# Windowed attention in half steps: two score groups as a pair, with one maximum and one exponential each

### What is the reference?

```python
def _layernorm(x, axis=-1, eps=1e-05): ...
def windowed_attention(q, k, v, window_size):      # q, k, v: (B * NH, S, D) = (128, 256, 8), window_size 64
    bh, S, D = q.shape
    scale = float(D) ** (-0.5)
    w2, w4 = (window_size // 2, window_size // 4)
    out = jnp.zeros_like(q)
    for i in range(0, S, w2):
        start = max(0, i - w4)
        end = min(S, i + window_size - w4)
        qw = q[:, start:end] * scale
        kw = k[:, start:end]
        vw = v[:, start:end]
        attn = jax.nn.softmax(jnp.einsum('bqd,bkd->bqk', qw, kw), axis=-1)
        wo = jnp.einsum('bqk,bkd->bqd', attn, vw)
        # out[start:end] = wo, blended with the window before over the part that they share
        ...
    return out
...
x = L0_attn_hidden_states                          # (8, 256, 128)
h = _layernorm(x, axis=-1) * (1 + ca) + sa         # ca, sa, ga, cb, sb, gb: from silu(c) @ wmod
x = x + ga * _L0_attn_ref(h, ...)                  # LN, q/k/v, windowed attention, projection, LN, gelu MLP
h = _layernorm(x, axis=-1) * (1 + cb) + sb
x = x + gb * _L0_ffn_ref(h, ...)                   # 8 experts, silu(x @ Wg) * (x @ Wu) @ Wd, weighted by a router
return x
```

### Which lines change?

Two groups of the same windows, one of each row half, become a pair: their matmuls alternate between the row halves, and a pair fills two neighbouring PSUM banks. One reduction takes the maxima of both banks and one activation their exponentials. Before, the two banks of `scores_a` (and of `scores_b`) were used by turns; now one pair of banks is used again and again. A step becomes two half steps. The transposes of the maxima stand at the head of a half step and write to the bank of the turned sums, and the rows that they become are first read in the half step behind it. The turn, the division and the gather of the odd windows and the output projection move to the next step. Normalisations, transposes and projections of later sequences change their places in the queues, and a step holds six `keep_busy` matmuls where it held nine. Copies of maxima, the bf16 parts of queries and keys, and several semaphores get two or three instances. Runs of four or more removed lines, which stand in the kernel above, are left out of the diff, as are the prologue and the new order of GpSimd's list.

```diff
--- before.py
+++ after.py
-        parts = sb("parts", [P, 3, 2, LINE], BF16)
         nm = sb("nm", [P, 8, H2])
         mp = sb("mp", [P, 2, 2, 2, H2], BF16)
-        mt = sb("mt", [4 * H2, S], BF16)
-        prob = [sb(f"prob{i}", [P, H2, 2, WIN]) for i in range(2)]
+        mt = [sb(f"mt{i}", [4 * H2, S], BF16) for i in range(2)]
+        prob = sb("prob", [P, 2, H2, 2, WIN])
...
-        bk = [ctx.enter_context(nc.psum_tensor(f"bank{i}", [P, 512], F32)) for i in range(8)]
-        psa, psb, (psv, pst), (w0b, w1b) = bk[0:2], bk[2:4], bk[4:6], bk[6:8]
+        psa, psb = [ctx.enter_context(nc.psum_tensor(f"pair{i}", [P, 2, 512], F32)) for i in range(2)]
+        bk = [pair[:, i, :] for pair in (psa, psb) for i in range(2)]
+        bk += [ctx.enter_context(nc.psum_tensor(f"bank{i}", [P, 512], F32)) for i in range(4, 8)]
+        (psv, pst), (w0b, w1b) = bk[4:6], bk[6:8]
...
-        mrow_ready = sem("mrow_ready")
+        mrow_ready = [sem(f"mrow_ready{i}") for i in range(2)]
...
             write_parts(1)
+            read_stacks(1)
             write_mrow(0, 0)
-            read_stacks(1)
+            write_parts(2)
...
             def step(b):
                 write_mrow(b, 1)
-                if b == 0:
-                    write_parts(2)
-                elif b + 2 < B:
+                if b + 2 < B:
                     read_stacks(b + 2)
                 if b + 1 < B:
                     write_mrow(b + 1, 0)
-                if b == 0:
-                    read_stacks(2)
                 if b + 3 < B:
                     write_parts(b + 3)
...
-            def spans(g):
-
-                eo, par, sel = g // 4, g // 2 % 2, g % 2
-                return par, [(half, 32 * (4 * sel + 2 * half + eo)) for half in range(2)]
-
-            def scores_a(b, g):
-
-                pe.wait_ge(stack_ready, after(stack_ready, 96 * (b + 1)))
-                if g == 0:
-                    pe.wait_ge(mt_ready, after(mt_ready, 2 * b))
-                else:
-                    pe.wait_ge(max_done, after(max_done, 8 * b + g - 1))
-                par, halves = spans(g)
-                eo, n = g // 4, b % DEEP
-                rows_ = slice(64 * par, 64 * par + ROWS)
+            def spans(eo, sel):
+
+                return [(half, 32 * (4 * sel + 2 * half + eo)) for half in range(2)]
+
+            def scores_a(b, pair):
+
+                if pair == 0:
+                    pe.wait_ge(stack_ready[b % DEEP], after(stack_ready[b % DEEP], 96 * (b // DEEP + 1)))
+                pe.wait_ge(max_done, after(max_done, 4 * b + pair))
+                eo, sel, n = pair // 2, pair % 2, b % DEEP
                 for h2 in range(H2):
-                    for half, at in halves:
-                        m = pe.matmul(psa[g % 2][WIN * half:WIN * half + WIN, WIN * h2:WIN * h2 + WIN],
-                                      qst[n][eo][rows_, h2, at:at + WIN], kst[n][rows_, h2, at:at + WIN],
-                                      start=True, stop=True)
-                m.then_inc(a_done, 1)
-
-            def scores_b(b, g):
-
-                pe.wait_ge(mrow_ready, after(mrow_ready, 128 * b + 64 * (g // 4 + 1)))
-                if g:
-                    pe.wait_ge(exp_done, after(exp_done, 8 * b + g - 1))
-                par, halves = spans(g)
-                bank, eo, n = psb[g % 2], g // 4, b % DEEP
-                rows_ = slice(64 * par, 64 * par + MROWS)
+                    for half, at in spans(eo, sel):
+                        for par in range(2):
+                            rows_ = slice(64 * par, 64 * par + ROWS)
+                            m = pe.matmul(psa[WIN * half:WIN * half + WIN, par, WIN * h2:WIN * h2 + WIN],
+                                          qst[n][eo][rows_, h2, at:at + WIN], kst[n][rows_, h2, at:at + WIN],
+                                          start=True, stop=True)
+                            if h2 == H2 - 1 and half == 1:
+                                m.then_inc(a_done, 1)
+
+            def scores_b(b, pair):
+
+                eo, sel, n = pair // 2, pair % 2, b % DEEP
+                if sel == 0:
+                    pe.wait_ge(mrow_ready[eo], after(mrow_ready[eo], 64 * (b + 1)))
+                pe.wait_ge(exp_done, after(exp_done, 4 * b + pair))
                 for h2 in range(H2):
-                    for half, at in halves:
-                        m = pe.matmul(bank[WIN * half:WIN * half + WIN, WIN * h2:WIN * h2 + WIN],
-                                      kst[n][rows_, h2, at:at + WIN], qst[n][eo][rows_, h2, at:at + WIN],
-                                      start=True, stop=True)
-                m.then_inc(b_done, 1)
-
-            def transpose_m(b, hf, bank):
+                    for half, at in spans(eo, sel):
+                        for par in range(2):
+                            rows_ = slice(64 * par, 64 * par + MROWS)
+                            m = pe.matmul(psb[WIN * half:WIN * half + WIN, par, WIN * h2:WIN * h2 + WIN],
+                                          kst[n][rows_, h2, at:at + WIN], qst[n][eo][rows_, h2, at:at + WIN],
+                                          start=True, stop=True)
+                            if h2 == H2 - 1 and half == 1:
+                                m.then_inc(b_done, 1)
+
+            def transpose_m(b, hf):
+
                 pe.wait_ge(mp_step, after(mp_step, 4 * b + 2 * hf + 2))
+                pe.wait_ge(norm_step, after(norm_step, 3 * (2 * b + hf - 2)))
                 for sel in range(2):
-                    m = pe.transpose(bank[0:32, 64 * sel:64 * sel + 64].bitcast(BF16),
+                    m = pe.transpose(pst[0:32, 64 * sel:64 * sel + 64].bitcast(BF16),
                                      mp[:, sel].rearrange("p c a h -> p (c a h)"), idb[:])
                 m.then_inc(mt_done, 1)
 
-            def probs_v(b, gp):
-                n = b % 2
-                pe.wait_ge(exp_done, after(exp_done, 8 * b + 2 * gp + 2))
-                pe.wait_ge(v_ready, after(v_ready, 4 * (b + 1)))
-                eo, par = gp // 2, gp % 2
-                if par == 0:
+            def probs_v(b, pair):
+                eo, sel, n = pair // 2, pair % 2, b % 2
+                pe.wait_ge(exp_done, after(exp_done, 4 * b + pair + 1))
+                if pair == 0:
+                    pe.wait_ge(v_ready, after(v_ready, 4 * (b + 1)))
+                if sel == 0:
                     pe.wait_ge(pvs_ready, after(pvs_ready, 2 * b + eo))
-                for hg in range(2):
-                    for sel in range(2):
+                for par in range(2):
+                    for hg in range(2):
                         for ct in range(4):
                             h2, at = 4 * hg + ct, S * par + P * hg + WIN * sel
                             m = pe.matmul(psv[32 * ct:32 * ct + 32, at:at + WIN],
-                                          vb[n][:, eo, H2 * par + h2, sel, :, :], prob[par][:, h2, sel, :],
+                                          vb[n][:, eo, H2 * par + h2, sel, :, :], prob[:, par, h2, sel, :],
                                           start=True, stop=True)
                 m.then_inc(pv_done, 1)
 
             def turn_sums(b, eo):
 
                 pe.wait_ge(pvs_ready, after(pvs_ready, 2 * b + eo + 1))
-                pe.wait_ge(norm_step, after(norm_step, 3 * (2 * b + eo)))
+                pe.wait_ge(mt_ready, after(mt_ready, min(2 * b + eo + 3, 2 * B)))
...
+            def half_step(b, eo):
+
+                ahead, prep, later = b + 1 < B, b + 3 < B, b + 4 < B
+                if eo == 0:
+                    transpose_m(b, 1)
+                elif ahead:
+                    transpose_m(b + 1, 0)
+                scores_b(b, 2 * eo)
+                if ahead:
+                    scores_a(b + 1, 2 * eo)
+                if eo == 0:
+                    if prep:
+                        pe.wait_ge(att_ready, after(att_ready, b - 1))
+                        project_qk(b + 3)
+                    if not ahead:
+                        turn_tokens(0)
+                    if b:
+                        turn_sums(b - 1, 1)
+                else:
                     if ahead:
...
+                        if prep:
+                            pe.wait_ge(qk_ready, after(qk_ready, 4 * (b + 4)))
+                        project_v(b + 1, 0)
+                        project_v(b + 1, 1)
+                    if b:
+                        project_out(b - 1)
+                    if not ahead:
+                        turn_tokens(1)
+                    turn_sums(b, 0)
+                if b or eo:
+                    keep_busy(3)
+                probs_v(b, 2 * eo)
+                scores_b(b, 2 * eo + 1)
+                if ahead:
+                    scores_a(b + 1, 2 * eo + 1)
+                if eo == 0:
+                    if b:
+                        if prep:
+                            pe.wait_ge(qk_ready, after(qk_ready, 4 * (b + 4)))
+                        gather_context(b - 1)
+                elif later:
```

(204 more changed lines are left out.)

62 lines of the change are left out of this document (13 added, 49 removed).

### Where does the old version spend its time?

The page is one execution under the profiler, slowest core; times in us unless marked ns, Lnnn a source line. Parts: engine busy times, 40 slices in busy tenths (PEclk is TensorE's granted clock), DMA queues, the critical chain, the costliest instruction groups (busy, mean ns, idle before and its releaser), DMA issues.

```text
span 338.9 us, 10357 instructions
## 1 busy us (share of the span) xinstructions
PE 284.3 (84%) x4168; PEld 223.3 (66%) x4168; DVE 224.2 (66%) x634; ACT 141.1 (42%) x282; POOL 75.3 (22%) x116
## 2 busy tenths in 40 slices
PE   4865479599897988969998899887899989999992
PEld 2323356387775766747876787565697779778992
DVE  7554764466758376452645626498857898798986
ACT  1343136328354462734226235654536216624220
POOL 5453240311403141000101010215540024003020
PEclk9775558859789796995558557999989999999999
DMA  6107752377617365271710340000000000101011
GB/s 183 43 0 202 167 120 47 106 164 174 172 35 177 92 122 150 52 186 35 142 22 6 120 143 3 0 2 0 0 2 1 0 2 0 32 2 31 2 32 32
DMA packets 21902, 23.71 MB, mean 70 GB/s; under 512 B 3296, under 2 KB 18528, under 8 KB 21856
## 3 DMA queue, kind: packets, MB, share of 16 engines
q1 hardware_dynamic: 21856, 23.06, 27.2%
HBM read 14.67 MB, written 8.13 MB: 67 GB/s over the span
## 4 chain that ended last, share of the span: by engine, by line
PE 47%; DVE 17%; issue 9%; SPq 8%; DMA 8%; ACT 7%; POOL 2%; ACTq 0%; DVEq 0%; POOLq 0%
PE bank L655 6%; SPq L285 5%; PE bank L407 5%; PE bank L450 4%; DMA qst<-mt 4%; PE bank L371 4%; PE bank L430 3%; PE bank L392 3%; DVE xh L1032 3%; PE bank L440 3%; PE bank L637 3%; PE bank L639 3%; PE bank L638 3%; DVE acc L1371 2%; DMA vmsk<-in_vmask 2%
## 5 line engine op out<-in xcount | busy, mean ns | idle before, releaser
L1073 DVE TENSOR_REDUCE nm<-bank 128x8 f32<-128x512 f32 x64 | 43.6, 688 | 28.3 <-PE bank L392 28.2
L878 POOL TENSOR_TENSOR rs<-ve,mhalf 128x2 f32<-128x2 f32 (+1 forms) x24 | 19.4, 810 | 137.4 <-DVE ve L1029 130.6
L740 ACT ACTIVATE prob<-bank 128x512 f32<-128x512 f32 x64 | 36.6, 600 | 29.1 <-PE bank L407 28.6
L392 PE MATMUL bank<-kst,qst 48*64 48x64 bf16 x1024 | 32.5, 213 | 6.4 <-issue 4.3
L830 ACT ACTIVATE sg<-bank 128x512 f32<-128x512 f32 x32 | 18.9, 601 | 43.5 <-PE bank L639 42.0
L655 PEld LDWEIGHTS bank<-wds,hh 128*128 128x128 f32 x256 | 32.3, 191 | 7.0 <-issue 5.4
L655 PE MATMUL bank<-wds,hh 128*128 128x128 f32 x256 | 33.7, 277 | 2.8 <-DVE acc L1371 2.3
L392 PEld LDWEIGHTS bank<-kst,qst 48*64 48x64 bf16 x1024 | 25.4, 125 | 16.0 <-issue 13.3
L407 PE MATMUL bank<-qst,kst 50*64 50x64 bf16 x1024 | 31.0, 213 | 3.9 <-DMA qst<-mt 3.5
L430 PE MATMUL bank<-prob,vb 128*32 128x64 f32 x1024 | 27.8, 258 | 7.6 <-issue 4.7
L1371 DVE SCALAR_TENSOR_TENSOR acc<-bank,rt,acc 128x128 f32<-128x128 f32 x112 | 32.6, 341 | 1.2
(11 more groups left out here) (140 smaller groups left out, 498.8 us busy)
## 6 DMA issues: line engine op xcount, KB each, us to landing
qst<-stack_scratch SPq DMA_DIRECT2D x32, 216.0 KB, 4.8
stack_scratch<-parts SPq DMA_DIRECT2D x16, 216.0 KB, 2.5
kst<-stack_scratch SPq DMA_DIRECT2D x16, 216.0 KB, 5.0
stack_scratch<-parts SPq DMA_DIRECT2D x16, 144.0 KB, 2.4
stack_scratch<-parts SPq DMA_DIRECT2D x16, 72.0 KB, 2.1
qst<-mt SPq DMA_DIRECT2D x64, 4.0 KB
out_x<-fin SPq DMA_DIRECT2D x4, 256.0 KB, 2.3
xs<-in_x SPq DMA_DIRECT2D x1, 896.0 KB, 7.2
```

Of the source, the lines that this page charges most:

```text
L392: m = pe.matmul(psa[g % 2][WIN * half:WIN * half + WIN, WIN * h2:WIN * h2 + WIN], qst[n][eo][rows_, h2, at:at + WIN], kst[n][rows_, h2, at ...
L740: act.activation(prob[g // 2 % 2][:, :, g % 2, :], psb[g % 2][:].rearrange("p (h q) -> p h q", h=H2), ACT.Exp).then_inc(exp_done, 1)
L1073: dve.tensor_reduce(nm[:, g, :], psa[g % 2][:].rearrange("p (h k) -> p h k", h=H2), AX_X, ALU.max, negate=True).then_inc(max_done, 1)
```

### How long did it take before?

| what | us |
|---|---|
| time, median of 3 runs (lowest, highest) | 341.01 (338.57, 344.02) |
| profiled execution, its own time | 340.69 |
| its span | 338.9 |
| TensorE busy (PE) | 284.3 (84%) |
| VectorE busy (DVE) | 224.2 (66%) |
| ScalarE busy (ACT) | 141.1 (42%) |
| GpSimd busy (POOL) | 75.3 (22%) |

### Faster or slower?

The edit saved 8.1% of the run time.

The changed kernel takes 312.21 us (median of 4 runs, 310.18 to 314.43) against 342.44 us of the kernel before, measured beside it (median of 4, 338.57 to 344.02). An execution more than 1.5% longer than the shortest of its kernel counts as slow, and every ratio in this text is one of fast executions alone, every median one of all of them. That ratio is 0.919, with a 95% interval of 0.907 to 0.931. The profiled execution spans 310.5 us, 28.4 us less than the 338.9 us of before. Busy time of TensorE fell from 284.3 to 243.5 us, of VectorE from 224.2 to 219.7 us, of ScalarE from 141.1 to 138.9 us. The mean granted clock of TensorE is 0.89 where it was 0.83.

The account below looks back on a forecast made before the run. It took a step to be bound by a chain of two trips and a tail, afterwards by one trip per half step and TensorE's work. Steps of 16.3 instead of 20.5 us, over six and a half, save 25 us: 316 us, 301 to 337.

Parts of the forecast that it names:

- The chain of a step: Attention loop before the change: two trips of the maxima (one 5.3 us, one alike) and a 5.1 us tail fill 20.5 us.
- The length of the new step: Attention loop after the change: a step takes about 16.3 us instead of 20.5.
- six and a half steps: Whole kernel: the saving counts some six and a half steps' worth, as start and end overlap less; 25 us go.
- TensorE's work: TensorE in a step: 14.5 to 15 us after the change, from some 17.5 us, by shared fill and three fewer fillers.
- The time in which it waits: In a new step: 1.5 us for waits on single-buffered maxima and exponentials and for queues shifted into each other.
- one trip with its transpose and copy: In a half step: a lower bound of about 6.3 us, beside TensorE's work.
- Little work saved: VectorE and ScalarE, per step: eight maxima of 688 ns and exponentials of 600 ns become four each of perhaps 1.25 and 1.1 us.
- The other side: Whole kernel: one buffer serialises work, TensorE idles more, its clock falls; step 21.3 us, kernel 347 us; chance of slower 0.11.

### Why was the prediction right, and where its terms were off?

The main cause of the gain is the new order: the end of a step (turn of the sums, division, gather, output projection; its tail) no longer stands ahead of the transpose of the odd windows' maxima and of what hangs on that. With the transpose put back behind gather and projection, and everything else as changed, two runs took 330.3 and 337.5 us, where the changed kernel takes 312.2. A step, from one sequence's first exponential to the next one's, lasted 20.9 us in it from the second on, against 17.5 us in the changed kernel; the first step, which has no tail before it, lasted 17.2 us. In steps at like clock (0.86 to 0.91) the means are 19.8 us in the kernel before, 17.4 us in the changed one and 19.8 us with the order put back, although TensorE was busy for less of them in the last (13.4 us a step) than in the first (16.9 us).

Point by point:

- **The chain of a step.** The prediction read from the trace that a step of 20.5 us is bound by two trips of the maxima through small transfers (about 5.3 us each) and by a tail of 5.1 us, end to end. That is true of the step that was read, and of few others. In the seven steps from projection to projection of the kernel before, the tail is always on the chain of waits, both trips are in two of them (116 to 137 and 178 to 197 us), and neither is in two others (96 to 116 and 137 to 157 us), which took 19.9 and 20.2 us all the same. TensorE waited for a trip for only 3.5 us between 60 and 205 us; after the change it waited for none between 60 and 180 us. What stands on the chain from 137 to 157 us is TensorE's own work, exponentials, a stall for which the trace shows no cause, and the tail, from its turn (L440) on:

```profile
144.11 0.98 ACT prob L740 x2
...
148.80 2.47 issue
...
152.31 0.67 PE bank L440 x4
...
154.11 2.08 PE bank L450 x8
```

- **The length of the new step.** Forecast was a step of 16.3 us instead of 20.5; measured are 17.4 us instead of 19.8. The step gave 2.4 us where 4.2 were forecast, and the seven steps 16.9 us.
- **Why the total came near all the same.** The sum counted six and a half steps, since start and end would gain less (and six and a half times 4.2 is 27.3, not the 25 that it took off). Start and end gained more: the first exponential starts 5.6 us earlier, the last sequence takes 9.6 us instead of 17.2, at a clock of 1.00 instead of 0.55, and what follows takes 1.7 us more. These 11.5 of 28.4 us were not foreseen, and no run tried them alone. The range of 301 to 337 us held the time, but that the forecast of 316 us lies only 4 us from the 312.2 is to that extent luck.
- **Two terms in the sum of the step were mis-sized.** TensorE's work was put at 14.5 to 15 us a step; it is 13.2 us (17.0 before). The time in which it waits was put at 1.5 us; it is 4.1 us. The work fell further, in the main because the scores' busy time nearly halved, from 63.5 to 33.1 us in the whole kernel: 18.5 us of that came with groups of 32 matmuls in place of 16 and the new order around them, and alternating the row halves took off another 11.9 us. The Trainium skill, "TensorEngine Tiling (Array Packing)", Key Properties, says that different tiles of the array can load weights and multiply in parallel; the trace agrees, with 33.1 us against 45.0 us for the same matmuls in turn. But of those 11.9 us only about 5 reached the end of the kernel (317.5 us with the halves in turn). The waiting is larger because a new chain appeared that the prediction had not named: scores, one maximum of 1.22 us, GpSimd's cut in two instructions, transpose. TensorE stood 15.4 us for it in eleven places between 60 and 180 us. So a half step of 8.7 us is set neither by one trip with its transpose and copy (put at 6.3 us) nor by TensorE's work alone (6.6 us).
- **"Little work saved" by one maximum and one exponential a pair.** Right: with two of each the kernel took 313.1 us.
- **The other side.** The rival was that TensorE would idle more and its clock fall. It does idle more (29.0 us in the seven steps, 19.4 before), but the clock rose, from 0.83 to 0.89 in the mean. Part of the gain, the last sequence above all, may be that clock; the 2.4 us of a step are not, as the steps at like clock show.

The order alone would hardly have done it either; that is argued and not shown. In the kernel before, TensorE was busy for 17.0 us of a step, and for 16.9 us in its steps at 0.86 to 0.91; a step now takes 17.4 us, which with that work would leave next to no time for waits. In that kernel, moving one transpose ahead of the tail took 341.2 us in the median of four runs (334.4 to 346.6) beside 342.8 us, no clear gain. And the smaller work alone, with the order put back, was worth 9 us by the medians and nothing in the steps. How large the gain of the complete new order would be without any pairing was not tried.

### What carries over to other kernels?

Read both bounds of a repeated step before moving work: the chain that comes back to itself and the busy time of the fullest engine (here 17.0 of 19.8 us). Read the chain in several steps: here the trips, on it in the step that was read, were missing from it in two of seven. If chain and busy time lie close together, lowering one shows little, as both one-sided runs here did (9 us with less work in the old order, under 2 us with one dependence shortened, by the medians); change both. A round trip that cannot be made shorter can be started half a step earlier and used half a step later; the next chain here was the one through the engine with the smallest share, GpSimd. And when work moves from one step to the next, measure the step at a mark that has not moved with it.

### What did the hardware show that was not expected?

- In the kernel before, leaving out matmuls whose result is not used made nothing faster: without the 72 of its steps the profiled clock was 0.79 instead of 0.83 and four runs took 345.8 to 360.3 us (median 353.8), beside 333.0 to 346.1 us (median 341.9) with them. In the changed kernel leaving out its 45 left the clock at 0.889 and the time at 312.1 us.
- With these matmuls left out and one transpose moved ahead in the kernel before, the granted clock stood at 0.50 (1.2 GHz) in three steps on end, from 117 to 188 us, while the profile counts TensorE busy for 65.3 of the 70.8 us. The Trainium skill, "TensorE: Matmul & The Clock Gate", Part 1, says that the default state is throttled and that activity releases it; the trace does not show why it stayed at 0.50 in these steps, which is left open.
- A stretch in which TensorE stood idle for more of the time got the higher clock: the last sequence's exponentials of the changed kernel span 9.64 us, with TensorE busy for 7.43, at 1.00; those of before 17.22 us, with 16.48 busy, at 0.55.
